# Pairwise field products: another order of the pairs, with more of the output leaving in coupled stores

### What does this kernel compute?

```python
F = x.shape[1]                                   # 24
pairs = np.array(list(itertools.combinations(range(F), 2)))
pi, pj = pairs[:, 0], pairs[:, 1]
p = jnp.einsum('bpe,pef->bpf', x[:, pi, :], W) * x[:, pj, :]   # (2048, 276, 128)
```

### What does the change do?

The rows come in another order: the rows among the last seven fields (17 to 23), then those of fields 4 to 0 with each other and with the seven, after which these five leave SBUF; then rows 16 to 5 with the seven and among themselves, after which the seven leave; at the end fields 4 to 0 are loaded anew, one by one, for their rows with fields 5 to 16. One field more is loaded twice (five in place of four). 224 pairs leave in coupled stores, in place of 108. Fields are loaded ten pairs ahead in place of eight, by preference into pages that have been free for six pairs; coupling is allowed up to the last six pairs. The work on each pair and its splits is as before.

```diff
-STREAMED = 5
+TWICE = 5
+EARLY = 7
-X_AHEAD = 8
+X_AHEAD = 10
 ENOUGH_FREE = 8
+RESTED = 6
+SINGLE_AT_END = 6
...
-        rows = [(i, list(range(i + 1, s))) for i in range(s - 1)]
-        rows += [(i, list(range(max(i + 1, s), fields))) for i in range(fields - 2, -1, -1)]
+        twice, early, between = range(TWICE), range(fields - EARLY, fields), range(TWICE, fields - EARLY)
+        rows = [(i, list(early)[i - fields + EARLY + 1:], 1) for i in reversed(early[:-1])]
+        rows += [(i, list(twice)[i + 1:] + list(early), 1) for i in reversed(twice)]
+        rows += [(i, list(early) + list(range(i + 1, fields - EARLY)), 1) for i in reversed(between)]
+        rows += [(i, list(between), 2) for i in reversed(twice)]
...
-        loads[0] += [(f, 1) for f in range(s)] + [(fields - 1, 1), (fields - 2, 1)]
-        for r in range(s, len(rows)):
-            i = rows[r][0]
-            if i != s - 1:
-                loads[self.first[r] - X_AHEAD].append((i, 2 if i < s else 1))
+        loads[0] += [(fields - 2, 1), (fields - 1, 1)]
+        for r, (i, _, nth) in enumerate(rows[1:], 1):
+            loads[max(0, self.first[r] - X_AHEAD)].append((i, nth))
...
-        def for_field():
-            alone = [k for k in free if k ^ 1 not in free]
-            return take((alone or free)[0])
+        def for_field(q):
+            rested = [k for k in free if q - free_since[k] >= RESTED]
+            alone = [k for k in rested if k ^ 1 not in free]
+            return take((alone or rested or free)[0])
...
-                self.joined.append(enough and q % 2 == 0 and q + 1 < self.first[-1])
+                self.joined.append(enough and q % 2 == 0 and q + 1 < n - SINGLE_AT_END)
```

More of the change, by code:

```diff
@@ L18 @@
 DVE_BLOCK = 2
-X_AHEAD = 8
+X_AHEAD = 10
 ENOUGH_FREE = 8
+RESTED = 6
+SINGLE_AT_END = 6
 class Plan:
     def __init__(self, fields):
-        s = STREAMED
-        rows = [(i, list(range(i + 1, s))) for i in range(s - 1)]
-        rows += [(i, list(range(max(i + 1, s), fields))) for i in range(fields - 2, -1, -1)]
+        twice, early, between = range(TWICE), range(fields - EARLY, fields), range(TWICE, fields - EARLY)
[3 more added lines that the diff above has]
+        rows += [(i, list(between), 2) for i in reversed(twice)]
         self.rows = rows
-        self.pairs = [(i, j) for i, js in rows for j in js]
+        self.pairs = [(i, j) for i, js, _ in rows for j in js]
         assert sorted(self.pairs) == [(i, j) for i in range(fields) for j in range(i + 1, fields)]
         self.row_of, self.first, self.last = [], [], []
-        for r, (_, js) in enumerate(rows):
+        for r, (_, js, _) in enumerate(rows):
             self.first.append(len(self.row_of))
@@ L45, in __init__ @@
         for q, (i, j) in enumerate(self.pairs):
-            end_of_use[j] = q
+            end_of_use[j, 1] = q
+        for r, (i, _, nth) in enumerate(rows):
+            end_of_use[i, nth] = max(self.first[r], end_of_use.get((i, nth), 0))
         loads = [[] for _ in range(n + 1)]
-        loads[0] += [(f, 1) for f in range(s)] + [(fields - 1, 1), (fields - 2, 1)]
-        for r in range(s, len(rows)):
-            i = rows[r][0]
-            if i != s - 1:
-                loads[self.first[r] - X_AHEAD].append((i, 2 if i < s else 1))
+        loads[0] += [(fields - 2, 1), (fields - 1, 1)]
+        for r, (i, _, nth) in enumerate(rows[1:], 1):
+            loads[max(0, self.first[r] - X_AHEAD)].append((i, nth))
         self.loads = loads
@@ L64, in __init__ @@
         stores, last_store = [0] * PAGES, [None] * PAGES
-        gone, freed = {}, {}
+        gone, freed, free_since = {}, {}, [-RESTED] * PAGES
         self.load_after, self.load_freed, self.piece_after = {}, {}, []
@@ L70, in take, with put_back @@
             return k
-        def for_field():
-            alone = [k for k in free if k ^ 1 not in free]
-            return take((alone or free)[0])
+        def for_field(q):
+            rested = [k for k in free if q - free_since[k] >= RESTED]
+            alone = [k for k in rested if k ^ 1 not in free]
+            return take((alone or rested or free)[0])
+        def put_back(k, q):
+            free.append(k)
+            free_since[k] = q
         for q in range(n):
@@ L78, in __init__ @@
                 for page in gone.pop(q - 1, ()):
-                    free.append(page)
+                    put_back(page, q)
                     freed[page] = q
                 if not self.joined[q - 1]:
-                    free.append(self.piece_page[q - 1])
+                    put_back(self.piece_page[q - 1], q)
                 elif q % 2 == 0:
-                    free += self.piece_page[q - 2:q]
+                    for page in self.piece_page[q - 2:q]:
+                        put_back(page, q)
             for f, nth in loads[q]:
-                page = for_field()
+                page = for_field(q)
                 self.field_page[f, nth] = page
@@ L89, in __init__ @@
                 self.load_freed[f, nth] = freed.pop(page, 0)
[L90 to L96, removed]
+                gone.setdefault(end_of_use[f, nth], []).append(page)
             if q % 2 and self.joined[q - 1]:
@@ L117, in row_load @@
     def row_load(self, r):
-        i = self.rows[r][0]
-        return (i, 2 if r > STREAMED - 1 and i < STREAMED - 1 else 1)
+        return (self.rows[r][0], self.rows[r][2])
     def loaded(self, f, nth):
@@ L340, in _ @@
             split_x(0, DVE_BLOCK)
-            landed = set()
+            landed = {plan.rows[0][0]}
             for q in range(PAIRS):
```

### What did one profiled run look like?

One profiled execution on the slowest core, in us unless ns is written; L12 is line 12 of the kernel. 1 busy time (PEld: TensorE's weight loads), 2 busy tenths in 40 slices (PEclk: granted clock), 3 DMA queues, 4 the chain that ended last, 5 costly groups with the idle time before them and its releaser, 6 DMA issues.

```text
span 816.5 us, 9245 instructions
## 1 busy us (share of the span) xinstructions
PE 770.3 (94%) x3312; PEld 621.6 (76%) x3312; DVE 678.4 (83%) x581; ACT 147.5 (18%) x385; POOL 240.7 (29%) x361
## 2 busy tenths in 40 slices
PE   6999999999998999899989999999999999999995
PEld 4778788887776777677767877888778788787884
DVE  3999789988786979696969869899799798896995
ACT  3542221122110121111102111121110210212110
POOL 4884343333131322231313122131221411312210
PEclk9999999999999999999999999999999999999998
DMA  8999999999999999999999999999999999999997
GB/s 348 431 428 426 431 426 425 430 427 427 427 432 428 427 428 426 420 425 417 404 416 379 411 405 385 424 408 417 394 409 425 414 411 411 419 419 392 409 425 324
DMA packets 46845, 337.47 MB, mean 413 GB/s; under 512 B 5200, under 2 KB 5200, under 8 KB 15056
## 3 DMA queue, kind: packets, MB, share of 16 engines
q1 hardware_dynamic: 34272, 297.55, 87.1%
q10 hardware_dynamic: 12528, 39.33, 12.5%
HBM read 47.45 MB, written 289.41 MB: 413 GB/s over the span
## 4 chain that ended last, share of the span: by engine, by line
PE 50%; DMA 35%; DVE 10%; issue 2%; POOL 2%; ACT 0%; DVEq 0%; POOLq 0%
DMA out_dram<-pages 35%; PE prod_ps L265 17%; PE prod_ps L267 17%; PE prod_ps L266 17%; DVE pages L361 9%; POOL x_lo L229 1%; DVE x_lo L337 1%; DMA pages<-x_dram 0%; POOL w_lo L221 0%; DVE pages L366 0%; ACT x_hi L306 0%; DVEq L139 0%; POOLq L220 0%
## 5 line engine op out<-in xcount | busy, mean ns | idle before, releaser
L361 DVE TENSOR_TENSOR pages<-prod_ps,pages 128x1024 f32<-128x1024 f32 x550 | 646.6, 1218 | 113.7 <-DMA out_dram<-pages 90.0
L265 PE MATMUL prod_ps<-x_hi,w_hi 128*128 128x512 f32 x1104 | 437.3, 396 | 37.4 <-DVE pages L361 15.9
L267 PE MATMUL prod_ps<-x_hi,w_lo 128*128 128x512 f32 x1104 | 432.6, 392 | 0.0
L266 PE MATMUL prod_ps<-x_lo,w_hi 128*128 128x512 f32 x1104 | 432.4, 392 | 0.0
L221 POOL TENSOR_TENSOR w_lo<-w_sb,w_hi 128x128 fp32r<-128x128 f32 x276 | 132.3, 482 | 521.6 <-ACT w_hi L293 509.7
L265 PEld LDWEIGHTS prod_ps<-x_hi,w_hi 128*128 128x128 f32 x1104 | 208.7, 189 | 100.0 <-issue 34.4
L267 PEld LDWEIGHTS prod_ps<-x_hi,w_lo 128*128 128x128 f32 x1104 | 208.7, 189 | 44.4
L266 PEld LDWEIGHTS prod_ps<-x_lo,w_hi 128*128 128x128 f32 x1104 | 209.1, 189 | 41.4
L293 ACT CAST w_hi<-w_sb 128x128 fp32r<-128x128 f32 x276 | 81.4, 299 | 616.4 <-PE prod_ps L267 603.5
L229 POOL TENSOR_TENSOR x_lo<-pages,x_hi 128x512 fp32r<-128x512 f32 x81 | 109.6, 1356 | 32.5 <-ACT x_hi L306 30.3
L306 ACT CAST x_hi<-pages 128x512 fp32r<-128x512 f32 x108 | 66.6, 621 | 29.8 <-PE prod_ps L267 15.2
## 6 DMA issues: line engine op xcount, KB each, us to landing
out_dram<-pages SPq DMA_DIRECT2D x167, 1024.0 KB, 9.5
out_dram<-pages SPq DMA_DIRECT2D x54, 2048.0 KB, 19.2
pages<-x_dram ACTq DMA_DIRECT2D x21, 1024.0 KB, 12.0
w_sb<-w_dram ACTq DMA_DIRECT2D x66, 256.0 KB, 9.7
pages<-x_dram SPq DMA_DIRECT2D x6, 1024.0 KB, 13.0
pages<-x_dram SPq DMA_DIRECT2D x4, 256.0 KB, 4.1
out_dram<-pages SPq DMA_DIRECT2D x4, 256.0 KB, 7.1
w_sb<-w_dram SPq DMA_DIRECT2D x3, 256.0 KB, 7.6
```

The lines of the kernel that those rows point to most:

```text
L265: nc.tensor.matmul(prods[:, cols(b)], hi[:], x_hi[g % X_SLOTS][:], start=True, stop=False)
L266: nc.tensor.matmul(prods[:, cols(b)], hi[:], x_lo[g % X_SLOTS][:], start=False, stop=False)
L267: nc.tensor.matmul(prods[:, cols(b)], lo[:], x_hi[g % X_SLOTS][:], start=False, stop=True).then_inc(prod_ready, 1)
L361: nc.vector.tensor_tensor(page[k][:, half], prod_ps[q % 2][:, half], src[:, half], ALU.mult).then_inc(piece_done, 1)
```

### What were the times without the change?

| what | value |
|---|---|
| time before, median of 3 runs | 818.65 us (818.63 to 819.86) |
| profiled execution: its own time | 818.45 us |
| profiled execution: span | 816.5 us |
| TensorE matmuls, busy | 770.3 us (94%), 3,312 of them |
| VectorE busy | 678.4 us (83%) |
| GpSimd, ScalarE busy | 240.7 us, 147.5 us |
| moved by DMA | 337.47 MB, mean 413 GB/s |
| stores of one piece, of two pieces | 167 (and the last in quarters), 54 |
| VectorE idle, waiting for a page's store | 90.0 us, 93 times |

### What did the forecast say?

The prediction took transfers to bound the kernel nearly everywhere: 61.5 MB at 410 GB/s (150 us), 265.1 MB at 428 (619 us) and 36.5 us for the ends made 805.5 us. It predicted 805 us, range 796 to 814.

### What happened to the run time?

Slower: a run takes 0.62% more time than it did.

The changed kernel takes 824.15 us (823.87 to 825.07), beside 819.25 us of the kernel before on the same chip: ratio 1.0062, 95% interval 1.0047 to 1.0077. It is 5 us slower, where 13 us faster was forecast. The profiled execution has a span of 822.0 us.

A forecast was written before the change was run, and what follows sets the result against it.

The forecast's parts named there:

- the term that was to bring it: Stores after about 330 us: 116 more pairs stored in couples move at 428 GB/s in place of 410.
- the transfers bound the kernel: Nearly everywhere: DMA engines set the time, with TensorE close behind at a floor of 772 us.
- I read the 4% as the price of the single store: 428 GB/s at 220 to 320 us with couples against 410 at 520 to 620 us with singles, laid to store form.
- The rival that the forecast named: Whole kernel: store form worth nothing, mean stays 413 GB/s, extra field added, 821 us; slower by over 0.2% had chance 0.08.
- the sum of 805.5 us: Whole kernel: 150 us for single pairs, 619 us for the other bytes, 36.5 us for the two ends.
- the first 20 us: Start of the kernel: left as before, with 6.9 MB moved.
- some microseconds: New start: short rows of one, two and three pairs may cost this much more, outside the sum.

### Why was the prediction wrong?

**The main cause.** Storing two pairs in one coupled store saves about 1% of the transfer's time, not 4%, and the new order opens two gaps in the transfers: one at 20 to 40 us, where rows of one to three pairs come first, and one at 605 to 620 us, where the first couple behind 46 single stores waits for pages that are still being stored. Three runs show it. With the couple at that place left single, the changed kernel took 821.4 us in place of 824.15. With the longest row first and all seven of its fields loaded at once, which closes the gap at the start and also moves that couple to pages that wait for no store, it took 816.1 us, 8 us less than the 824.15 and 2.5 us less than the kernel before. With all couples then made single it took 821.1 us. So it is these two gaps that turn a small gain into a loss of 5 us, and the gain was small because the term that was to bring it had the wrong size.

**Right in the main: the transfers bound the kernel.** In the changed kernel the last matmul ends at 805.5 us and stores go on for 16.5 us more, at 420 GB/s from 810 to 814 us. A field load moved into the empty time at the start (all seven fields loaded at once, the short rows kept first) gave back 2.0 us, where its 1.05 MB take 2.4 us at 428 GB/s. But TensorE is as full in places: from 620 to 720 us it is busy for 100.00 us of 100, with 442 matmuls, while 426 GB/s are moved.

**The step that failed: "I read the 4% as the price of the single store".** The forecast compared 428 GB/s at 220 to 320 us, with couples, with 410 GB/s at 520 to 620 us, with singles. But the two stretches differ in more than the store: late in the kernel before, 19 or 20 of the 24 pages hold fields, and four or five are left for pieces. With no couples at all, the kernel before still moved 423 to 424 GB/s from 40 to 220 us and took 3.3 us more in all; at 4% it would have been 13. In the packets the price is 618 against 611 ns for the same 16 KB, 1.15%. Taken out of the kernel with the gaps closed, all couples together, 224 pairs, were worth 5.0 us; the 116 pairs that the change adds have a share of 2.6 us in that (3.6 us by the 3.3 us for the 108 pairs of the kernel before). The forecast gave them about 15 us (805.5 us, with 2.4 us for the added field already in it). So the couples little more than pay for the field: 1.05 MB at 428 GB/s is 2.4 us. The rival that the forecast named, a form of store worth nothing and 821 us, was nearer, but had neither gap in it. A smaller slip: the sum of 805.5 us adds up a span and was set against a time, which in the profiled execution before is 2 us longer (818.45 against 816.5 us).

**What the 410 GB/s are instead.** In the kernel with the longest row first and only single stores, the rate is 423 GB/s at 220 to 320 us, 403 at 500 to 600 us, where five to seven pages are left for pieces, and 420 to 423 after that, with eleven. It follows the pages while the form of the store stays, though no run changed the pages alone. In the kernel before TensorE is 98.67 us of 100 busy at 520 to 620 us, as the forecast saw. At the pace that TensorE shows where it is never idle, 442 matmuls in 100 us, it makes 36.8 pairs, which with their matrices are 41.0 MB; with the one field loaded in that stretch this is 421 GB/s, an estimate. So about 7 of the missing 18 GB/s no form of store could have brought; the rest was not taken apart. The gain that the change did bring is mostly from the new order: from 720 to 800 us, with eleven pages for pieces, it moves 428 GB/s in place of 411, and with single stores alone 423.

**Why the DMA share misled.** It was 1.01 at 428 and at 410 GB/s, and 1.00 at 403. The share counts the time that packets took, and with few pages some packets take longer: the 8 KB packets of stores have a median of 309 ns in both cases, but a mean of 311 from 40 to 220 us and 319 from 500 to 600 us in the kernel before with no couples. Why they take longer no run shows. A share of 1 is not a proof that nothing but bytes sets the rate.

**Left out: the start.** The forecast took the first 20 us over unchanged and gave the short rows "some microseconds" outside the sum. Their price falls behind the first 20 us: with a row of one pair first TensorE has 22 matmuls done by 20 us in place of 37, six fields are loaded at the start in place of seven, and the first store, a couple, goes out at 22.45 us in place of 18.71. From 20 to 40 us 312 GB/s are moved in place of 433, 5.4 us. The runs put the start at 5.0 to 5.3 us (816.4 and 816.1 us with the longest row first, against 821.4 with the short rows first, the stall at 605 us weak or gone in all three), 2 of them for the seventh load.

**Not seen: the seam between singles and couples.** The first couple behind 46 singles took pages whose stores were just under way; VectorE waited 5.79 us for one of them, the couple could leave only after both of its pairs, and the transfers ran nearly dry, at a share of 0.16 from 605 to 610 us. By the bytes this cost 7.8 us; leaving that one couple single gave back 2 to 3 us only, though TensorE then ended 5.8 us earlier. The rest was lost again behind it, at 640 to 720 us and in a longer end, where the share of one DMA engine in 16 goes on for 7 us in place of 4. Why the end is longer stays open. The time lost in a gap was here more than what closing it brought.

**How near 428 GB/s is to a ceiling, and when a store lands.** The kernel before holds 428 GB/s for 100 us and more, and 413 GB/s over the whole span, 289 MB of it written. The Trainium skill, page "DMA: Bandwidth & Descriptors", section "Specifications", gives a ceiling of 435 GB/s at the ports of SBUF and a limit of about 358 GB/s for HBM per core, which it gets as half of what two cores share. The trace agrees with the first, which lies a little above the rate held; its 413 GB/s lie above the second, but one core alone ran here, so no run shows what two get. In the last 4 to 7 us of these kernels a sixteenth of the DMA share goes on alone. The same page of the Trainium skill, section "Why a DMA increments its semaphore by 16 and not by 1", says that a transfer counts as landed only when each of the engines that it runs on has finished its own part; these ends agree with that. By that rule a store frees its page at the pace of the last engine.

### What carries over to other kernels?

Price a form of transfer by its packets, or in two stretches that differ in nothing else, before the difference of two stretches is laid to it; here rate, free buffers and a nearly full TensorE changed together. Where transfers bound the kernel, write down for each stretch what it falls short of the best rate: the sum shows where a change can win, and a new order has to be followed through its start and its seams, where a buffer just handed to a store is asked for again. What closing a gap gave back was here at most the time of its missing bytes: about 5 us of 5.4 at the start, 2 to 3 of 7.8 at the seam.

### What did the runs show of the hardware that was not expected?

- A packet of 16 KB takes 611 ns and one of 8 KB 309 ns, so stores of rows of 8 KB lose 1.15% against 16 KB; the rates of the stretches, 423 to 424 against 428 GB/s, say the same.
- The end of the kernel can wait for about one DMA engine's work of the 16: a share of 0.03 to 0.08, one packet in flight at a time, for the last 4 us in the changed kernel and for 7 us with one couple less.
- In the kernel before without couples one field load held ScalarE for 23.1 us, as it waited for its page's store (the total rose by 3.3 us only, the price of the single stores included).
